# Cross and local attention in one program block, with the local input prepared in the last cross batch

## The chip, the core and the metric

The kernel runs on one core of a Trainium2 chip. The core has five engines with queues of their own: TensorE (PE in the profile; PEld is its weight load), VectorE (DVE), ScalarE (ACT), GpSimd (POOL) and SyncE (SP, which issues most DMAs here). Each engine works its queue in order, and they meet by semaphores. The metric is the device time of one execution in microseconds, lower is better.

## The reference

A gated layer of two parts on x (4 batches of 1024 rows of 256), cut to what matters:

```
x1  = x + tanh(g_xattn) * xattn(layernorm(x), context)   # 16 heads of 64, context of 77 rows of 192
n1  = layernorm(x1)
y   = layernorm(n1) * ln_w + ln_b
z   = x1 + tanh(g_ffn) * local(y)        # 8 heads of 64, windows of 64 rows, each with its two neighbour windows
s   = n1 . rt_q , n1 . rt_kv             # routing scores: 50 steps of an iteration, the best 128 and 256 rows
out = z + tanh(g_ffn) * (heavy(n1) for the 128 chosen rows, null_q for the others)
```

The parts that the change touches are cross attention, local attention and the start of the routing.

## The kernel before

Rows are worked in 32 tiles of 128, eight to a batch. Three program blocks follow each other, and at the end of each all engines meet.

**Cross attention.** The context's keys and values are projected once for all batches (L425), head pair by head pair, K and V in turn; keys go into KBD, in which the two heads of a pair stand on different rows and columns with zeros between (128 rows by 154 columns). From it and WqT, G is made for each batch (L440), so that scores are h times G; from the values and Wo, U is made (L494), so that the output is probabilities times U. G, U, h and the probabilities are split into a high and a low part (hi by ACT, lo by DVE as the difference) and multiplied in three passes (L478 scores, L510 output). The loop over a batch has ten steps t: step t turns the probabilities of tile t-2 (L464), scores tile t, turns the next h (L447), fills U (t = 0, 1) or the next batch's G (t = 8, 9), and multiplies tile t-2 by U. DVE does the maxima, the low parts, x1 (L377), its statistics (L382) and the routing products (L340), the reciprocal of the sums (L396) and the next normalise (L321). POOL multiplies the probabilities by the reciprocals (L202) and adds the bias to x (L199). On ACT, DVE and PE batches 0 to 2 are a loop and batch 3 is written out; on POOL all four are a loop.

**Local attention.** Its block begins with constants and small loads, the split of the weights Wst into Whi (ACT, L734) and Wlo (POOL, L691), the reciprocal roots of the variances, the first routing steps (scores folded by a matmul, L1113, their maxima, L1116 to L1118, a first guess and one sum, L1123), and the first four rows y, normalised, turned (L1135), scaled and split into ysplit. Then each batch projects q, k and v in 24 groups of six matmuls (L1173), twelve for its first four tiles, and scores, weighs and multiplies by windows; routing sums (L1123) and the next batch's first rows stand between. Batches 0 and 1 are a loop on ACT, DVE and PE, 2 and 3 written out.

**Heavy attention** for the chosen rows is a third block, which the change does not touch.

## Time and profile before

| what | value |
|---|---|
| median of 3 runs (lowest, highest) | 943.16 us (934.75, 944.9) |
| the profiled execution, its span | 945.87 us, 944.0 us |
| busy: PE, PEld | 837.7 us (89%), 726.8 us (77%) |
| busy: DVE, ACT, POOL | 515.0 us, 530.9 us, 255.5 us |
| mean granted clock of PE | 0.96 |

The span runs from the first to the last instruction; the rest of the execution's time lies around it. Cross attention reaches to about 376 us, local attention to about 840, and heavy attention to the end. A busy share is a mean over all of this, and says little on one place.

### The profile page before, as it was taken

To read this page: it belongs to the slowest core of one execution; us is meant where nothing else is said; L and a number is where in the kernel's file an instruction comes from. 1 tells how busy PE (TensorE), PEld (TensorE's weight loads), DVE (VectorE), ACT (ScalarE), POOL (GpSimd) and SP (SyncE) were. 2 spreads that over 40 slices of the span, in tenths; PEclk is the share of its full clock that TensorE was granted. 3 is DMA by queue.
4 is the path that set the end of the run, shared out by engine and by line. 5 is a ranking of instruction groups with operands and counts; after the bars stand their busy time and mean duration, and the time that the engine had idled before them with its cause. 6 is when DMAs were issued, how large, how long until landed. Compare 5 with 4: busy or idle time off the path is not lost. (4 is left out here: it accounts for less than half of the span.)

```text
span 944.0 us, 20296 instructions
## 1 busy us (share of the span) xinstructions
PE 837.7 (89%) x7222; PEld 726.8 (77%) x7222; DVE 515.0 (55%) x1453; ACT 530.9 (56%) x2093; POOL 255.5 (27%) x207
## 2 busy tenths in 40 slices
PE   4889998998999996498999989999899898969996
PEld 3679987997998896277787777887788677856774
DVE  2557667676766565643345334453775635543553
ACT  2677757857785883446564447555564256623332
POOL 3023312322331332302441123401342015652000
PEclk9999999999999999599999989999999889989998
DMA  9501100010000001100011000100011003220000
GB/s 267 186 21 35 35 24 17 28 44 2 34 34 23 23 29 40 51 2 1 18 36 41 1 1 29 41 23 1 7 36 52 1 1 129 69 65 10 6 6 12
DMA packets 31685, 34.93 MB, mean 37 GB/s; under 512 B 4144, under 2 KB 29808, under 8 KB 31600
## 3 DMA queue, kind: packets, MB, share of 16 engines
q1 hardware_dynamic: 29920, 30.80, 10.0%
q0 software_dynamic: 960, 2.62, 0.9%
q8 instruction: 51, 0.84, 0.4%
q10 hardware_dynamic: 720, 0.39, 0.2%
q14 instruction: 34, 0.28, 0.1%
HBM read 16.50 MB, written 13.11 MB: 31 GB/s over the span
## 5 line engine op out<-in xcount | busy, mean ns | idle before, releaser
L276 ACT ACTIVATE cross_probs<-psum,cross_mx 128x77 f32<-128x77 f32 x512 | 159.3, 362 | 57.3 <-DVE cross_mx L355 57.2
L711 POOL TENSOR_TENSOR window_E<-window_E,window_wrc 128x768 f32<-128x768 f32 x64 | 92.6, 1466 | 270.3 <-DVE window_wrc L1081 263.6
L202 POOL TENSOR_TENSOR cross_probs<-cross_probs,cross_rc 128x1232 f32<-128x1232 f32 x32 | 72.3, 2261 | 230.9 <-DVE cross_rc L396 230.9
L276 ACT ACTIVATION_READ_ACCUMULATOR cross_probs<-psum,cross_mx 128x1 f32 x512 | 124.6, 243 | 0.0
L779 ACT ACTIVATE window_E<-psum,window_wmx 128x192 f32<-128x192 f32 x256 | 104.0, 442 | 32.4 <-DVE window_wmx L1027 32.4
L510 PE MATMUL psum<-cross_Uhi,cross_pThi 128*128 128x256 f32 x320 | 93.1, 291 | 7.7 <-DVE cross_pTlo L363 7.7
L510 PE MATMUL psum<-cross_Uhi,cross_pTlo 128*128 128x256 f32 x320 | 90.5, 283 | 0.0
L510 PE MATMUL psum<-cross_Ulo,cross_pThi 128*128 128x256 f32 x320 | 90.5, 283 | 0.0
L1173 PE MATMUL psum<-window_ysplit,window_Whi 128*128 128x512 f32 x256 | 80.4, 421 | 4.9 <-DVE window_ysplit L852 2.6
L510 PEld LDWEIGHTS psum<-cross_Uhi,cross_pThi 128*128 128x128 f32 x320 | 60.9, 190 | 9.5 <-issue 6.7
L1027 DVE TENSOR_REDUCE window_wmx<-psum 128x4 f32<-128x768 f32 x64 | 58.2, 951 | 16.3 <-PE psum L1211 15.2
L792 ACT ACTIVATE window_wpT<-psum 128x512 f32<-128x512 f32 x64 | 34.8, 594 | 55.1 <-PE psum L1247 55.1
L1266 PE MATMUL psum<-window_WoT,window_OT 128*128 128x256 f32 x256 | 62.4, 387 | 3.7 <-ACT window_lnc L740 2.1
L1173 PEld LDWEIGHTS psum<-window_ysplit,window_Whi 128*128 128x128 f32 x256 | 48.8, 199 | 16.1 <-DVE window_ysplit L852 3.0
L510 PEld LDWEIGHTS psum<-cross_Ulo,cross_pThi 128*128 128x128 f32 x320 | 61.0, 191 | 0.0
L510 PEld LDWEIGHTS psum<-cross_Uhi,cross_pTlo 128*128 128x128 f32 x320 | 60.9, 190 | 0.0
L779 ACT ACTIVATION_READ_ACCUMULATOR window_E<-psum,window_wmx 128x1 f32 x256 | 58.7, 229 | 0.0
L265 ACT ACTIVATE cross_pThi<-psum 128x512 fp32r<-128x512 f32 (+1 forms) x96 | 44.4, 555 | 22.5 <-PE psum L464 22.5
L478 PE MATMUL psum<-cross_Ghi,cross_hThi 128*128 128x462 f32 (+1 forms) x192 | 54.5, 365 | 1.0 <-DVE cross_hTlo L328 1.0
L377 DVE SCALAR_TENSOR_TENSOR cross_x1b<-psum,all_tg,all_XR 128x256 f32<-128x256 f32 x32 | 15.5, 484 | 72.6 <-PE psum L510 72.6
L355 DVE TENSOR_REDUCE cross_mx<-psum 128x6 f32<-128x462 f32 (+1 forms) x96 | 52.3, 576 | 5.0 <-PE psum L478 5.0
L1266 PEld LDWEIGHTS psum<-window_WoT,window_OT 128*128 128x128 f32 x256 | 46.3, 191 | 10.0 <-ACT window_OT L810 2.5
(247 smaller groups left out, 1998.7 us busy)
## 6 DMA issues: line engine op xcount, KB each, us to landing
all_XR<-x SPq DMA_DIRECT2D x4, 1024.0 KB, 13.0
x_rows<-cross_x1b SPq DMA_DIRECT2D x32, 128.0 KB, 1.7
all_XR<-cross_x1b SPq DMA_DIRECT2D x32, 128.0 KB, 2.0
z_rows<-all_XR SPq DMA_DIRECT2D x32, 128.0 KB, 1.7
out<-window_outb SPq DMA_DIRECT2D x32, 128.0 KB, 1.7
window_Wst<-WqkvT SPq DMA_DIRECT2D x1, 1536.0 KB, 6.2
cross_WqT<-xWqT SPq DMA_DIRECT2D x1, 1024.0 KB, 18.0
cross_Wo<-xWo SPq DMA_DIRECT2D x1, 1024.0 KB, 11.8
```

What stands on the lines that cost most here:

```text
L202: pool.tensor_tensor(pr, pr, cols(rc[:, t % 2], M), ALU.mult).then_inc(probs_made, 1)
L265: act.activation(pThi[:, 512 * j:512 * j + w], banks_p[j][:, 0:w], ACT.Copy).then_inc(phi_made, 1)
L276: ins = act.activation(probs[:, t % 4, at], banks_s[j][:, M * hd - c0:M * (hd + 1) - c0], ACT.Exp, bias=mx[:, t % 2, hd:hd + 1], accum_out ...
L355: dve.tensor_reduce(mx[:, t % 2, c0 // M:c1 // M], banks_s[j][:, 0:c1 - c0].rearrange("p (h m) -> p h m", m=M), AX_X, ALU.max, negate=True ...
L478: ins = pe.matmul(banks_s[j][:, 0:c1 - c0], hh[:, t % 2, P * c:P * (c + 1)], g[:, c, c0:c1], start=(n == 0), stop=(n == len(passes) - 1))
L510: ins = pe.matmul(bank_o[:, 0:C], pt[:, P * q:P * (q + 1)], uu[:, q], start=(q == 0 and n == 0), stop=(q == KT - 1 and n == 2))
L711: pool.tensor_tensor(e, e, cols(rc[:, t % 2, 4 * g:4 * g + 4], 3 * W), ALU.mult).then_inc(probs_made, 1)
L779: ins = act.activation(E[:, t % 3, h], head_bank(h), ACT.Exp, bias=mx[:, t % 2, h:h + 1], accum_out=sm[:, t % 2, h:h + 1])
L792: act.activation(pT[:, 4 * g:4 * g + 4].rearrange("p h n -> p (h n)"), ps[4 + g], ACT.Copy).then_inc(pT_made, 1)
L1027: dve.tensor_reduce(mx[:, t % 2].rearrange("p (g i j) -> p g j i", i=2, j=2)[:, g], k["psum"][:, 2 * g:2 * g + 2, 0:6 * W].rearrange("p j ...
L1173: ins = pe.matmul(group_bank(n)[:], lhs, rhs, start=(q == 0), stop=(q == len(passes) - 1))
L1266: ins = pe.matmul(bank_o[:, 0:C], OT[:, P * p:P * (p + 1)], WoT[:, p], start=(p == 0), stop=(p == HP - 1))
```

## The change

1. The blocks of cross and local attention become one: their parts follow each other on each engine, and no barrier stands between. What the first local rows need (statistics, y, yT, the first half of ysplit, small weights, constants) is allocated from the start, in a class LocalInput, and its steps are methods that both parts call.
2. In the last cross batch ACT makes Whi in eight pieces, one a step; POOL makes Wlo in eight pieces behind its products; DVE makes the local roots of the first 24 tiles at t = 1, and normalises, scales and splits the first four local rows at t = 7, 8, 9; PE turns them at t = 8, 9.
3. In local batch 0 the routing's first steps, which stood before all projections, stand between them, and the last eight tiles' roots come first on DVE. Batch 0 is written out on ACT, DVE and PE, and with it batch 1.
4. The opening: K is projected first, then G of batch 0, then V; 24 transposes of the identity stand on PE ahead of K. The loads are in another order, and only tiles 0 to 15 are measured before the first score; 16 to 31 are measured in cross batch 0, two a step, which is written out on DVE.
5. KBD goes: G is made of 32 matmuls of 64 rows and 77 columns instead of 16 of 128 rows and 154. POOL copies the keys of the next batch into KN at t = 2.
6. Reciprocal roots in both parts are made on DVE alone, by a bit estimate and three Newton steps, without Ln and Exp on ACT.

```diff
+def rsqrt_newton(dve, out, a, tmp, sem, n):
+    dve.tensor_scalar(out.bitcast(I32), a.bitcast(I32), -0.5, RSQRT_BITS, ALU.mult, ALU.add).then_inc(sem, 1)
+    for m in range(3):
+        dve.wait_ge(sem, n + 3 * m + 1)
+        dve.tensor_tensor(tmp, out, out, ALU.mult).then_inc(sem, 1)
+        dve.wait_ge(sem, n + 3 * m + 2)
+        dve.scalar_tensor_tensor(tmp, tmp, -0.5, a, ALU.mult, ALU.mult).then_inc(sem, 1)
+        dve.wait_ge(sem, n + 3 * m + 3)
+        dve.scalar_tensor_tensor(out, tmp, 1.5, out, ALU.add, ALU.mult).then_inc(sem, 1)
...
+    def weight_low(self, pool, n):
+        w, hi, lo = self.weights(n)
+        pool.wait_ge(self.whi_made, n + 1)
+        pool.tensor_tensor(lo, w, hi.bitcast(F32), ALU.subtract).then_inc(self.wlo_made, 1)
...
         def sync(sp):
...
+            load_x(0, x_first)
             sp.dma_start(WqT[:], d["xWqT"].rearrange("(k p) n -> p k n", p=P)).then_inc(wq_loaded, 16)
+            sp.dma_start(Wkv[:, 1], d["xWv"].rearrange("(k p) n -> p k n", p=XKC)).then_inc(v_loaded, 16)
+            load_x(1, x_second)
             sp.dma_start(Wo[:], d["xWo"].rearrange("(k p) n -> p k n", p=P)).then_inc(wo_loaded, 16)
+            for q in range(2, B):
+                load_x(q, x_rest)
...
         def gpsimd(pool):
...
                     pool.tensor_tensor(pr, pr, cols(rc[:, t % 2], M), ALU.mult).then_inc(probs_made, 1)
+                    if t == 2 and not last:
+                        pool.wait_ge(g_mult, GN * (b + 1))
+                        pool.tensor_copy(KN[:], KH[:, :, bass.ds(b + 1, 1), :].rearrange("p x o m -> p x (o m)")).then_inc(kn_made, 1)
+                    if last:
...
+                        li.weight_low(pool, t)
...
         def vector(dve):
+            dve.wait_ge(x_first, 16)
+            for i in range(TB):
+                measure(i)
             for n in range(GN):
                 low_g(-1, n)
+            dve.wait_ge(x_second, 16)
+            for i in range(TB, 2 * TB):
+                measure(i)
+            deviations(0)
             normalise(0, 0)
...
+                    if last and t == 1:
+                        li.deviations(dve, 0, 0, (B - 1) * TB)
+                    if last and t == TB - 1:
+                        dve.wait_ge(li.loaded, 16 * 7)
+                        li.normalise(dve, 0, 0)
+                        li.normalise(dve, 0, 1)
...
+                        if first:
+                            if u == 0:
+                                dve.wait_ge(x_rest, 16 * (B - 2))
+                            measure(2 * TB + 2 * u)
+                            measure(2 * TB + 2 * u + 1)
+                            if u == TB - 1:
+                                deviations(1)
                         dve.wait_ge(pv_done, i + 1)
...
         def tensor(pe):
...
+            for _ in range(24):
+                pe.transpose(ps[7][:, 0:P], ident[:], ident[:])
+            pe.wait_ge(k_loaded, 16 * 2)
             for p in range(XP):
+                project(0, p, ps[p])
+            def make_g(b, c):
+                for p in range(XP):
+                    for j in range(2):
+                        rows, bank = slice(XD * j, XD * (j + 1)), g_bank(b, 4 * c + 2 * (p // 4) + j)
+                        keys = KH[rows, p, 0] if type(b) is int else KN[rows, p]
+                        ins = pe.matmul(bank[:, M * (p % 4):M * (p % 4 + 1)], WqT[rows, p, P * c:P * (c + 1)], keys,
+                                        start=True, stop=True)
...
+            for c in range(CC):
+                make_g(-1, c)
+            pe.wait_ge(v_loaded, 16)
+            for p in range(XP):
+                pe.wait_ge(g_lo, p + 1)
+                project(1, p, v_bank(p))
...
+                    if last and t >= TB:
+                        if t == TB:
+                            pe.wait_ge(exp_made, 3 * NT)
+                        for m in range(2):
+                            li.turn(pe, 0, 2 * (t - TB) + m)
...
                 for n in range(GH):
                     project(n)
+                    if first and n == 1:
+                        pe.wait_ge(k["cross_x1"], NT)
                     if n % 2 == 1 and n < 8:
+                        li.turn(pe, b, HB + n // 2)
+                    if first and n == 3:
+                        fold_scores()
+                    if first and n == 4:
+                        turn_maxima()
+                    if first and n == 5:
+                        spread_maxima()
+                    if first and n == 7:
+                        update(-1, first_total)
...
-            with pe.Fori(0, ROUTED) as b:
+            batch_row(0, "descend", first=True)
+            with pe.Fori(1, ROUTED) as b:
                 batch_row(b, "descend")
```

What stands on PE between the last cross product and the first local projections, before (L510 is the last cross product, L83 and L1109 the jumps from block to block, L1305 the entry of the loop, L1113 to L1123 the routing's first matmuls, L1135 the turns of the first four rows, L1173 a projection):

```order
L510 MATMUL psum<-cross_Uhi,cross_pTlo 128x256
L83 UNCONDITIONAL_BRANCH
L1109 UNCONDITIONAL_BRANCH
L1113 MATMUL psum<-window_fold,window_SM 128x64
L1116 MATMUL psum<-all_ident,window_own_max 1x128
L1118 MATMUL psum<-window_one,window_maxes 128x1
L1135 MATMUL psum<-all_ident,window_y 128x128 x4
L1123 MATMUL psum<-window_part,window_blocks 128x1
L1135 MATMUL psum<-all_ident,window_y 128x128 x4
L1305 UNCONDITIONAL_BRANCH
L1305 ISA
L1173 MATMUL psum<-window_ysplit,window_Whi 128x512 x2
```

The same place on PE in the changed kernel (L684 is the last cross product, L1268 a projection, L173 the turn of the fifth row, local_y):

```order
L684 MATMUL psum<-cross_Uhi,cross_pTlo 128x256
L1268 MATMUL psum<-local_ysplit,window_Whi 128x512 x2
L1268 MATMUL psum<-local_ysplit,window_Wlo 128x512 x2
L1268 MATMUL psum<-local_ysplit,window_Whi 128x512 x4
L1268 MATMUL psum<-local_ysplit,window_Wlo 128x512 x2
L1268 MATMUL psum<-local_ysplit,window_Whi 128x512 x2
L173 MATMUL psum<-all_ident,local_y 128x128 x2
```

The four first turns and the routing matmuls no longer stand ahead of the projections; two groups of projections follow the last cross product, then the turn of the fifth row, and the routing's matmuls come later among the groups.

DVE in the last cross batch at t = 1, in the changed kernel (L460 is the low part of h, L137 to L92 the local roots, L445 the low parts of U, L557 the reciprocal of the sums):

```order
L460 TENSOR_TENSOR cross_hTlo<-psum,cross_hThi 128x256
L137 TENSOR_SCALAR local_wLA<-all_MV 128x24
L138 TENSOR_SCALAR local_wLA<-all_MV 128x24
L140 TENSOR_TENSOR local_wLA<-local_wLA,all_MV 128x24
L85 TENSOR_SCALAR local_RR<-local_wLA 128x2x24
L88 TENSOR_TENSOR local_wLB<-local_RR 128x2x24
L90 SCALAR_TENSOR_TENSOR local_wLB<-local_wLB,local_wLA 128x2x24
L92 SCALAR_TENSOR_TENSOR local_RR<-local_wLB,local_RR 128x2x24
...
L445 TENSOR_TENSOR cross_Ulo<-psum,cross_Uhi 128x512 x2
L557 RECIPROCAL cross_rc<-cross_sm 128x16
```

Before, the low parts of U followed the low part of h at once; now the 13 instructions of the local roots (the last three stand three times) are between them.

## Rows read from the trace of the kernel before

**Rows 1.** The page, 40 slices of the span: PE's busy tenths and its granted clock.
```profile
PE   4889998998999996498999989999899898969996
PEclk9999999999999999599999989999999889989998
```
**Rows 2.** Windows: stretch, then busy us (instructions) of PE, PEld, DVE, ACT, POOL, PEclk, DMA share, GB/s.
```profile
378.00:400.00 22.00, 8.30 (x25) 5.78 (x26) 15.01 (x36) 10.24 (x16) 7.26 (x2) 0.50 0.19 55
```
**Rows 3.** Timeline of PE at the opening: start, us, engine, line, operation, count, idle before.
```profile
12.92 20.19 PE L425 MATMUL psum<-cross_ctx,cross_Wkv 96*128 96x308 f32 x64 [12.92 <-DMA cross_Wkv<-xWv]
...
39.15 1.05 PE L440 MATMUL psum<-cross_KBD,cross_WqT 128*128 128x154 f32 x6 [3.16 <-DVE cross_Glo L318]
...
44.14 0.68 PE L478 MATMUL psum<-cross_Ghi,cross_hThi 128*128 128x462 f32 x2 [1.02 <-DVE cross_hTlo L328]
```
**Rows 4.** DMA issues, 0 to 34 us: KB and us to landing; and SP's issue of Wk.
```profile
cross_WqT<-xWqT SPq DMA_DIRECT2D x1, 1024.0 KB, 18.0
...
cross_Wkv<-xWk SPq DMA_DIRECT2D x1, 768.0 KB, 8.0
...
1.22 0.43 SPq L152 DMA_DIRECT2D cross_Wkv<-xWk  x1
```
**Rows 5.** Timeline of DVE at the opening: one tile's statistics, two dependent steps of a root.
```profile
25.26 0.43 DVE L302 BATCH_NORM_STATS2 cross_bst<-all_XR 128x6 f32<-128x256 f32 x1 [2.72 <-DMA all_XR<-x]
25.61 0.17 DVE L295 BATCH_NORM_AGGREGATE all_MV<-cross_bst 128x2 f32<-128x6 f32 x1
...
36.92 0.19 DVE L521 TENSOR_TENSOR cross_LB<-cross_LC 128x32 f32<-128x32 f32 x1 [4.92 <-ACT cross_LC L247]
37.15 0.19 DVE L523 TENSOR_TENSOR cross_LB<-cross_LB,cross_LA 128x32 f32<-128x32 f32 x1
```
**Rows 6.** Timeline of PE from the last cross product to the first local scores.
```profile
381.48 0.69 PE L1113 MATMUL psum<-window_fold,window_SM 128*128 128x64 f32 x2 [8.41 <-DVE window_SM L867]
...
396.25 1.22 PE L1173 MATMUL psum<-window_ysplit,window_Whi 128*128 128x512 f32 x2 [2.56 <-DVE window_ysplit L852]
...
412.92 0.63 PE L1173 MATMUL psum<-window_Wlo,window_ysplit 128*128 128x512 f32 x2
...
414.32 0.63 PE L1173 MATMUL psum<-window_Wlo,window_ysplit 128*128 128x512 f32 x2
...
417.50 1.16 PE L1204 MATMUL psum<-window_KT,window_QT 64*128 64x128 f32 x16 [0.69 <-ACT window_V L766]
418.59 0.27 PE L1214 MATMUL psum<-window_masked,window_ones 64*64 64x64 f32 x2
```
**Rows 7.** Timeline of DVE and POOL in the same stretch.
```profile
375.90 0.24 DVE L407 TENSOR_SCALAR all_sraw<-cross_sb 128x8 f32<-128x8 f32 x2
...
382.65 6.65 POOL L691 TENSOR_TENSOR window_Wlo<-window_Wst,window_Whi 128x3072 fp32r<-128x3072 f32 x1 [5.12 <-ACT window_Whi L734]
...
383.99 5.38 DVE L878 COPY window_maxes<-window_maxes 1x128 f32<-1x128 f32 x1
```
**Rows 8.** Windows after the 3.16 us gap of rows 3.
```profile
40.30:41.50 1.20, 1.20 (x7) 1.20 (x6) 0.64 (x1) 0.50 (x1) 0.00 (x0) 0.50 0.44 123
...
43.50:44.50 1.00, 0.36 (x2) 0.35 (x3) 0.50 (x2) 0.98 (x3) 0.00 (x0) 0.96 0.00 0
```
**Rows 9.** Timeline of PE: one half refill of G, in cross batch 0.
```profile
120.39 2.27 PE L440 MATMUL psum<-cross_KBD,cross_WqT 128*128 x16
```
**Rows 10.** Timeline of DVE and PE, last cross batch, steps t = 1 and 2.
```profile
308.19 0.42 DVE L328 TENSOR_TENSOR cross_hTlo<-psum,cross_hThi 128x256 fp32r<-128x256 f32 x1 [1.36 <-ACT cross_hThi L239]
...
310.29 1.31 PE L464 MATMUL psum<-all_ident,cross_probs 128*128 128x128 f32 x10 [1.41 <-DVE cross_Ulo L313]
```
**Rows 11.** Timeline of DVE: one normalise of a looped batch, one of the last.
```profile
62.89 2.47 DVE L321 TENSOR_SCALAR cross_h<-all_XR,all_MV,all_RS 128x256 f32 x1
...
312.78 0.32 DVE L321 TENSOR_SCALAR cross_h<-all_XR,all_MV,all_RS 128x256 f32<-128x256 f32 x1
```
**Rows 12.** Timelines: DVE at cross batch 0's end, PE at the jump to local batch 1.
```profile
126.32 0.48 DVE L377 SCALAR_TENSOR_TENSOR cross_x1b<-psum,all_tg,all_XR 128x256 f32<-128x256 f32 x1 [1.54 <-PE psum L510]
...
510.45 0.73 PE L1173 MATMUL psum<-window_ysplit,window_Whi 128*128 128x512 f32 x2 [1.60 <-issue]
```

More of the change, by code:

```diff
@@ L1005, in batch_row @@
                 for t in range(HB, TB):
[L1006 removed]
+                    li.scale_shift(dve, b, t)
                     if t + 2 < TB:
[L1008 removed]
+                        li.normalise(dve, b, t + 2)
                     if t > HB:
[L1010 to L1011 removed]
+                        li.low(dve, b, t - 1)
+                    if first and t == HB:
+                        own_maxima()
+                    if first and t == HB + 1:
+                        row_maxima()
+                        first_guess()
+                    if first and t == HB + 2:
+                        first_sum(0)
+                li.low(dve, b, TB - 1)
+                if first:
+                    renew(1)
+                    for q in range(4):
+                        dve.wait_ge(k["cross_stored"][q], 32 * (NT // 4 + 1))
                 if stage == "name":
```

658 lines of the change are left out of this document (339 added, 319 removed).

## The prediction

> **What bounds the kernel now.** I read the page's slices first, then the timeline of each place where TensorE (PE) is thin, engine by engine, then the order of the instructions before and after. In the slices PE is at 80 to 100% nearly everywhere; it is thin in the first, in two late ones that the change leaves alone, and in slices 16 and 17, the last of them the only one where the granted clock shows 5 [rows 1]. Inside the cross batches and the local batches PE is the bound, so an edit there pays only if it shortens PE's queue or a wait in it. The change works on the two thin places. At the opening PE's first matmul starts at 12.92 us and the first score at 44.14 [rows 3]. Between cross and local attention PE's last cross product ends at 373.07 (381.48 less the 8.41 of idle before it), the first local projection starts at 396.25 and the first local score at 417.50 [rows 6]; from 378 to 400 PE is busy 8.30 us of 22, at a granted clock of 0.50, the lower level of 1.2 GHz [rows 2]. These two stretches, 44 and 44 us long, are what there is to win.
>
> **Opening.** Now K, V and G follow each other, V stands on the way to G, and G waits for its own banks. After the change the K weights need only what stood ahead of them before: issued at 1.22 us, they took 8.0 us to land [rows 4], so K can start at 9.2. K is half of the 64 records that took 20.19 us [rows 3]: 10.1 us at that mean, about 8.4 if the 24 transposes put ahead of it have brought PE to its upper clock. So K ends between 17.6 and 19.3. WqT is now third of the large loads instead of sixth; it took 18.0 us from issue when 4.8 MB were to come by then, and now has 3.0 MB [rows 4], so an estimate in proportion is 13 to 17 us: not late. G: 32 matmuls of 64 rows and 77 columns, each two records, 64 in all. The trace has no such matmul. Nearest is the local score, also 64 rows with the two halves of the rows in turn: 16 records from 417.50 to its next line at 418.59, 68 ns each [rows 6]. The G of before took 2.27 us for 16 records, 142 ns each [rows 9]. I take 68, since what sets it there (64 rows, alternate halves, different banks) is the same: 4.4 us; the other end is 9.1. G is done at about 23, its low parts a microsecond later. VectorE (DVE) then measures eight more tiles, 0.43 + 0.17 us each [rows 5], 4.8 us, and makes the reciprocal roots in 11 dependent steps of 0.23 us (the distance of two such steps [rows 5]), 2.5 us; V (8.4 to 10.1 us on PE) runs beside this. From there to the first score are a normalise, two transposes, and the 1.02 us that PE waited for the low part [rows 3]: 2.1 us together. That makes 33 to 36; I take 34.5, so **9.6 us** are won, bounds 7 to 11. The Ln and Exp table loads of ScalarE (ACT) go away here, but they were beside the G work.
>
> **Between cross and local.** Weights, the first four rows, constants and small loads now lie in the last cross batch, and PE goes from its last cross product straight into a projection. What is late next is the fifth row: DVE must first finish the last x1 row (its tail ends at 376.1 [rows 7]), then 13 root steps for the last eight tiles, 3.0 us, two products and a normalise, about 0.9 (an estimate). So the fifth row is there at 380.1, while PE has done two projections of 1.40 us each (412.92 to 414.32 is six matmuls, one group [rows 6]) by 375.9: PE waits about 4.2 us, for all that is queued behind that transpose. A gap of 3.16 us earlier in the trace [rows 3] was followed by a stretch at 0.50 that was over at 43.5 [rows 8], some 3.2 us, of which half, 1.6 us, is lost; I count that once here. PE's sum is then 373.07 + 12 x 1.40 + 1.0 for four transposes (what 396.25 to 417.50 leaves after the groups and the slow stretch) + 1.5 for four small routing matmuls (0.69 a pair when cold [rows 6]) + 4.2 + 1.6 + 2.0 for waits on the routing chain, whose Ln and Exp now stand between ACT's evacuations (three times the 0.69 us that PE waited for ACT at that place [rows 6]) = 400.2. The first local score moves from 417.50 to 400.2: **17.3 us** won, bounds 13 to 20. In it the one copy of 128 numbers that took 5.38 us, and ended with GpSimd's (POOL's) 6.65 us product [rows 7], has no such product beside it any more.
>
> **Smaller gains.** Local batch 0 and 1 were a loop and are now written out: PE's jump back cost 1.60 us of nothing but issue [rows 12], so **1.6**. DVE's cross batch 0 is written out too. In the looped batches the normalise after a reciprocal came a tenth of a microsecond later than in the written-out last batch and stood 2.47 us beside POOL's product instead of 0.32 [rows 11], twice in each looped batch, six such rows in all; batch 0 should go the way of the last: **2.6** (bounds 0 to 4.3).
>
> **What it costs.** (a) At the end of cross batch 0 DVE gets two more measured tiles (1.2 us) and the second eleven steps (2.5). It had 1.54 us of idle there [rows 12], and its next batch starts on what it ends late: **2.2** lost, bounds 0 to 3. (b) In the last cross batch 13 steps stand between the low part of h (308.19) and the two low parts of U for which PE already waited 1.41 us at 310.29 [rows 10]: 3.0 us straight on PE's path, and the gap of 4.4 us then is longer than the one that was followed by half clock, so another 1.6: **4.6**, bounds 1 to 5. (c) The refills of G, six halves in cross batches 0 to 2: 32 records each for the 16 of before. At 68 ns they take 2.2 us against 2.27: **0**; at 142 ns they take 4.5, 13.6 us in all. (d) The eight weight pieces: each takes POOL an eighth of 6.65 us [rows 7], and ACT no more, in tiles in which both wait for DVE; the local rows in DVE's queue stand ahead of waits for PE's product. I count **1.0** for DVE steps that meet POOL, bounds 0 to 2.2. Its small loads follow x on SP's queue, long before their use; WoT goes out only with the last cross product, 27 us ahead of its first use. The barrier between the blocks falls in the gap already counted.
>
> A place where the Trainium skill bears on (d): the 5.38 us copy and the 2.47 us normalise each lasted as long as a POOL product [rows 7, 11]. The Trainium skill, SBUF — State Buffer, section "SBUF: two separate sides", says that DVE and GpSimd share a port pair that one of them holds for a whole instruction, while the other waits. The trace agrees in these two rows; by this rule the split of the weights on POOL is no free work, and it is the second rival below.
>
> **Sum.** 9.6 + 17.3 + 1.6 + 2.6 - 2.2 - 4.6 - 0 - 1.0 = 23.3 us. The profiled execution took 945.87 us (944.0 of span and 1.87 around it); it becomes 922.6. The median of the runs shown is 943.16, 2.7 lower, which gives 919.9: I say **920**. Timed runs of before lie between 934.75 and 944.9, so about 1% is what a measurement of this kernel can tell from no change.
>
> **Rivals.** First, the routing chain holds PE link by link: each of fold, two turns of maxima, and the first update stands in PE's queue between projections, and each may wait for DVE or ACT. For it: the chain took from 381.48 to 396.25 before, with little of PE in it [rows 6], and a PE that stops and goes stayed at 0.50 all that time [rows 2]. Against: between two links there is now a projection of 1.40 us or more, and the copy is no longer held. If the lower clock lasted for six groups, 8.4 us more: 928, up to 932 with the chain's waits; chance 0.17.
>
> Second, port collisions: each weight piece holds DVE for its whole length, eight times 0.83 us and some 0.6 for null (an estimate, by its 256 columns to 3072), 7.3 instead of the 1.0 I count, at the normalise in batch 3 that PE waits for: 926; chance 0.08. Against it, in the tiles where both were written out the normalise came first [rows 11].
>
> Third, slower than before: the 64-row matmuls of G do not run side by side, and each record takes its own time. Place: six refills and the opening, 256 records. Above 68 ns, each 10 ns more costs 2.6 us, so from about 160 ns the change loses; at 284 ns, twice G's records of before, it is 55 us, some 975. Against it stands the score row; for it, that its columns are 77 and not 128, so that what is not column time weighs more. At 142 ns it is 18 or 19 us, some 938, within 1% of before. Chance of slower 0.05, of the middle 0.04.
>
> Fourth, the change does not do what it says: the prepared rows push the cross batch's end by as much as they save, since DVE works them between two waits of PE; then 13 us of the 17.3 are lost: 933. DVE had idle time before x1 in each of these tiles, so 0.03.
>
> Fifth, better: the roots hide in DVE's idle time and no clock falls: 4.6 + 1.6 + 2.2 come back, 911; chance 0.08.
>
> **How the numbers follow.** The forecast (914 to 925) has 0.55. The range must leave out no more than 0.2: I set it from 909 to 933, which takes in the first two rivals, the better case and the bounds of the opening and the gap, and leaves out the two cases of G. Faster by over 1%, that is below 933.7: 0.89; within 1%: 0.06; slower by over 1%: 0.05.
>
> **What will show it.** In the changed profile: first cross score at 33 to 36 us; G's 64 records at the opening in 4.4 us, 2.2 us for each refill; the first looped normalise of 2.47 us only from batch 1 on; PE waiting about 4 us for U's low part in the last cross batch, with 0.50 behind it; PE going from its last cross product into a projection at once, stopping after two of them for the fifth row for about 4 us; 27 us from last cross product to first local score, where 44 stood. I am wrong if G's records take over 100 ns, if the clock stays low through the first local projections, or if the local batches, which are the same work, come out longer.

## The result, and the profile after

The changed kernel takes 911.85 us in the median of 4 runs (906.06 to 916.1), beside 939.27 for the kernel before (934.75 to 944.9, 4 runs): a ratio of 0.9691, with a 95% interval of 0.9649 to 0.9732, which is 25 to 33 us less. Timed again later, it gave 915.34 (907.42 to 921.61, 6 runs) against 942.36, 0.9709 (0.9657 to 0.976). (These ratios, like those of the experiments, are of the fast runs alone and are not the quotient of the two medians.) The forecast was 920 with a range of 909 to 933; 911.85 lies in the range, below the narrower 914 to 925 that had a chance of 0.55, and 915.34 lies in both. The profiled execution took 916.1 us (a span of 914.3) where 945.87 (944.0) stood.

In the slices of the changed kernel (the busy share of TensorE and its granted clock), no slice of the cross part and none at its end is thin any more; [rows 1] had one at the opening and two between cross and local.

```profile
PE   8999989998999898898999989998999899968996
PEclk9999999999999999898999999999999999979998
```

The rest is read in TensorE's timeline, place by place: start, length, line, operation, count, and in brackets the idle time before it and what ended it. "Half clock" is the lower of the two levels of the granted clock, shown as 0.50. The opening, for [rows 3]:

```profile
8.52 10.25 PE L580 MATMUL psum<-cross_ctx,cross_Wkv 96*128 96x308 f32 x32 [1.59 <-DMA cross_Wkv<-xWk]
19.38 3.80 PE L596 MATMUL psum<-cross_KH,cross_WqT 64*128 64x77 f32 x64 [0.61 <-ACT cross_KH L351]
23.11 8.56 PE L580 MATMUL psum<-cross_ctx,cross_Wkv 96*128 96x308 f32 x32
32.23 0.41 PE L604 MATMUL psum<-all_ident,cross_h 128*128 128x128 f32 x2 [0.56 <-ACT cross_vT L374]
33.66 0.77 PE L648 MATMUL psum<-cross_Ghi,cross_hThi 128*128 128x462 f32 x2 [1.01 <-DVE cross_hTlo L460]
```

The first score starts at 33.66 us, not at 44.14. K starts when its weights land, G is 3.80 us long, V lies behind it. The last cross batch, for [rows 10]: TensorE's turn of the first probabilities and the start of the third score, and ahead of it the same microseconds on VectorE, first and last of the 13 root steps and the low parts of U behind them.

```profile
302.81 1.53 PE L629 MATMUL psum<-all_ident,cross_probs 128*128 128x128 f32 x10 [3.91 <-DVE cross_Ulo L445]
304.00 1.12 PE L648 MATMUL psum<-cross_Ghi,cross_hThi 128*128 128x462 f32 x2
```
```profile
298.22 0.42 DVE L460 TENSOR_TENSOR cross_hTlo<-psum,cross_hThi 128x256 fp32r<-128x256 f32 x1 [1.36 <-ACT cross_hThi L366]
298.56 0.17 DVE L137 TENSOR_SCALAR local_wLA<-all_MV 128x24 f32<-128x24 f32 x1
...
301.23 0.21 DVE L92 SCALAR_TENSOR_TENSOR local_RR<-local_wLB,local_RR 128x48 f32<-128x48 f32 x1
301.47 1.29 DVE L445 TENSOR_TENSOR cross_Ulo<-psum,cross_Uhi 128x512 fp32r<-128x512 f32 x2
```

TensorE waits 3.91 us where it waited 1.41, for U's low parts, and those stand behind the roots. The boundary, for [rows 6], on TensorE and then on VectorE:

```profile
366.82 0.28 PE L684 MATMUL psum<-cross_Uhi,cross_pTlo 128*128 128x256 f32 x1
366.94 0.64 PE L1268 MATMUL psum<-local_ysplit,window_Whi 128*128 128x512 f32 x2
...
373.80 0.66 PE L173 MATMUL psum<-all_ident,local_y 128*128 128x128 f32 x2 [3.89 <-issue]
374.11 1.20 PE L1268 MATMUL psum<-local_ysplit,window_Whi 128*128 128x512 f32 x2
...
379.37 0.33 PE L1218 MATMUL psum<-local_fold,local_SM 128*128 128x64 f32 x2
...
381.07 0.38 PE L1222 MATMUL psum<-all_ident,window_own_max 128*1 128x128 f32 x2
...
383.20 0.38 PE L1226 MATMUL psum<-local_one,window_maxes 1*128 1x1 f32 x2
...
393.36 0.90 PE L1299 MATMUL psum<-window_KT,window_QT 64*128 64x128 f32 x11 [0.73 <-issue]
```
```profile
370.22 0.17 DVE L137 TENSOR_SCALAR local_wLA<-all_MV 128x8 f32<-128x8 f32 x1
...
372.57 0.17 DVE L92 SCALAR_TENSOR_TENSOR local_RR<-local_wLB,local_RR 128x16 f32<-128x16 f32 x1
372.78 0.47 DVE L986 TENSOR_TENSOR local_SM<-all_sraw,local_RR 64x64 f32<-64x64 f32 x2
373.29 0.73 DVE L146 TENSOR_SCALAR local_y<-all_XR,all_MV,local_RR 128x256 f32<-128x256 f32 x2
```

TensorE goes from the last cross product into a projection with nothing between, stops after two for 3.89 us until the roots let the fifth row through, and then meets the fold and both turns of maxima without a wait. From the last product's end (367.10) to the first local score it is 26.26 us, where 44.4 stood. What follows the stop is slow for two projections: the windows of 373.80 us on (columns: window, its length, busy time of TensorE, its weight loads, VectorE, ScalarE and GpSimd, granted clock, DMA share, GB/s) show the lower level in the first two, a mean of 0.79 in the third, and the upper level after it.

```profile
373.80:376.00 2.20, 2.20 (x7) 1.81 (x8) 1.27 (x4) 0.00 (x0) 0.00 (x0) 0.50 0.26 88
376.00:378.00 2.00, 2.00 (x6) 1.62 (x5) 0.00 (x0) 0.90 (x2) 0.00 (x0) 0.50 0.00 0
378.00:380.00 2.00, 2.00 (x10) 1.62 (x10) 0.00 (x0) 0.65 (x2) 0.00 (x0) 0.79 0.00 0
380.00:383.00 3.00, 3.00 (x15) 1.96 (x14) 1.92 (x7) 0.96 (x3) 0.00 (x0) 1.00 0.00 0
```

Each stage is measured from its first score to the next stage's, in TensorE's timeline. The rows are named as the experiments below; after and after_again are two profiled executions of the changed kernel, before and before_again of the one before. Columns: start of the first cross score; cross batches 0, 1 and 2; the last from its first score to its last product; from there to the first local score; the rest of the span; mean granted clock of the execution as recorded.

| kernel | first score | 0 | 1 | 2 | last | gap | rest | clock |
|---|---|---|---|---|---|---|---|---|
| before | 44.14 | 81.97 | 83.46 | 83.42 | 80.07 | 44.44 | 526.5 | 0.960 |
| before_again | 42.87 | 82.00 | 83.47 | 83.42 | 80.05 | 43.59 | 520.2 | 0.969 |
| after | 33.66 | 80.96 | 84.91 | 83.50 | 84.07 | 26.26 | 520.9 | 0.966 |
| after_again | 33.59 | 79.39 | 84.91 | 83.54 | 84.96 | 26.22 | 520.9 | 0.966 |
| roots_later | 33.51 | 79.38 | 84.91 | 83.59 | 80.02 | 25.35 | 523.1 | 0.970 |
| row_first | 35.16 | 80.94 | 84.91 | 83.51 | 84.08 | 21.20 | 519.3 | 0.970 |
| g_apart | 33.01 | 80.64 | 85.52 | 84.76 | 84.18 | 25.52 | 519.0 | 0.975 |
| k_v_g | 33.29 | 80.92 | 84.98 | 83.51 | 84.06 | 26.42 | 519.1 | 0.970 |
| roots_b0_early | 35.10 | 81.43 | 82.95 | 83.51 | 85.18 | 26.41 | 519.0 | 0.966 |
| written_out | 31.88 | 79.38 | 82.09 | 80.15 | 83.76 | 26.44 | 518.9 | 0.973 |
| turn_in_v | 29.66 | 79.52 | 84.90 | 83.57 | 84.02 | 25.49 | 520.6 | 0.972 |
| all_edits | 31.53 | 80.03 | 80.16 | 80.15 | 79.68 | 21.21 | 522.2 | 0.973 |
| all_and_warm | 29.50 | 80.04 | 80.15 | 80.16 | 79.66 | 21.21 | 514.6 | 0.984 |
| warm_only | 31.93 | 79.39 | 84.97 | 83.52 | 84.09 | 26.31 | 521.0 | 0.970 |

Batch 0 lasts about 79.4 or about 80.9 according to the clock in its first score alone: 18 records in 5.18 us in one execution of the changed kernel and 3.62 in the other. The last batch differs in the same way, 84.07 and 84.96: the lower level at the wait for U set in earlier and lasted longer in the second execution.

### The profile page after: what moved, and what is told of

It is laid out like the page before. It is cut to its first block and busy times, and to the rows that moved or that the text cites. A ratio compares the mean times of both kernels' runs of the same rounds, so it can differ in the third digit from the quotient of the medians.

```text
span 914.3 us, 20083 instructions
## 1 busy us (share of the span) xinstructions
PE 836.4 (91%) x7374; PEld 728.4 (80%) x7374; DVE 515.4 (56%) x1496; ACT 521.5 (57%) x2092; POOL 254.6 (28%) x217
## 5 line engine op out<-in xcount | busy, mean ns | idle before, releaser
L684 PE MATMUL psum<-cross_Uhi,cross_pThi 128*128 128x256 f32 x320 | 93.3, 292 | 5.4 <-DVE cross_pTlo L499 5.4
L684 PE MATMUL psum<-cross_Ulo,cross_pThi 128*128 128x256 f32 x320 | 90.6, 283 | 0.0
L684 PE MATMUL psum<-cross_Uhi,cross_pTlo 128*128 128x256 f32 x320 | 90.6, 283 | 0.0
L684 PEld LDWEIGHTS psum<-cross_Uhi,cross_pThi 128*128 128x128 f32 x320 | 61.2, 191 | 7.2 <-issue 4.8
L684 PEld LDWEIGHTS psum<-cross_Ulo,cross_pThi 128*128 128x128 f32 x320 | 61.4, 192 | 0.0
L684 PEld LDWEIGHTS psum<-cross_Uhi,cross_pTlo 128*128 128x128 f32 x320 | 61.3, 192 | 0.0
L392 ACT ACTIVATE cross_pThi<-psum 128x512 fp32r<-128x512 f32 (+1 forms) x96 | 44.1, 548 | 17.6 <-PE psum L629 17.6
L648 PE MATMUL psum<-cross_Glo,cross_hThi 128*128 128x462 f32 (+1 forms) x192 | 52.5, 355 | 0.0
L648 PE MATMUL psum<-cross_Ghi,cross_hTlo 128*128 128x462 f32 (+1 forms) x192 | 52.1, 353 | 0.0
L499 DVE TENSOR_TENSOR cross_pTlo<-psum,cross_pThi 128x512 fp32r<-128x512 f32 (+1 forms) x96 | 51.3, 590 | 0.0
```

Of the source, the lines that this page charges most:

```text
L392: act.activation(pThi[:, 512 * j:512 * j + w], banks_p[j][:, 0:w], ACT.Copy).then_inc(phi_made, 1)
L499: dve.tensor_tensor(pTlo[:, at], banks_p[q][:, 0:w], pThi[:, at].bitcast(F32), ALU.subtract).then_inc(plo_made, 1)
L648: ins = pe.matmul(banks_s[j][:, 0:c1 - c0], hh[:, t % 2, P * c:P * (c + 1)], g[:, c, c0:c1], start=(n == 0), stop=(n == len(passes) - 1))
L684: ins = pe.matmul(bank_o[:, 0:C], pt[:, P * q:P * (q + 1)], uu[:, q], start=(q == 0 and n == 0), stop=(q == KT - 1 and n == 2))
```

## The experiments

**The first 24 tiles' roots elsewhere (roots_later).**

```diff
-                    if last and t == 1:
+                    if last and t == 4:
                         li.deviations(dve, 0, 0, (B - 1) * TB)
```

> The changed kernel with one edit: the 13 root steps of the first 24 tiles stand in the fifth tile of the last cross batch instead of the second. Theory: they alone made TensorE's wait for the low parts of U 3.91 us where 1.41 stood before, and the half clock behind it; then the wait is back at 1.4, the third score is back from 5.05 to 3.6 us, and from the batch's first score to its last cross product it takes 80.1 to 81.0 us for the 84.07 of the changed kernel; the span falls by 3 to 4 us, from 914.3 to about 911. Rival: the weight pieces on ScalarE and GpSimd hold that tile; then the wait stays over 3 us and the batch over 83.

The time is 0.9646 of before (0.9582 to 0.971). The wait is 1.41 us again, and the score behind it runs at full clock, 3.61 us for its 18 records:

```profile
298.67 1.31 PE L629 MATMUL psum<-all_ident,cross_probs 128*128 128x128 f32 x10 [1.41 <-DVE cross_Ulo L445]
299.74 0.68 PE L648 MATMUL psum<-cross_Ghi,cross_hThi 128*128 128x462 f32 x2
```

The last batch takes 80.02 us, the 80.07 of before, with all weight pieces and all four prepared rows still in it. So the roots alone were the cost, 2.5 us of wait and 1.5 of half clock, and the pieces and rows cost nothing that can be seen.

**The fifth row ahead of the last roots (row_first).**

```diff
-                if first:
-                    scores_of_rows()
                 li.normalise(dve, b, HB)
                 li.normalise(dve, b, HB + 1)
+                if first:
+                    scores_of_rows()
```

> The changed kernel with one edit: at the start of the local part VectorE normalises the fifth and sixth row ahead of the root steps of the last eight tiles, which these rows do not need. Theory: the 3.89 us for which TensorE stopped after two projections are the root steps; the stop falls to about 0.7, the half clock behind it goes, the fold of the routing scores waits about 0.5, and from the last cross product to the first local score it takes 21 to 22 us for 26.26. Rival: what the roots gave up is taken by the routing chain, which now starts later between TensorE's projections, link by link: 24 to 26 us, with waits ahead of the small products.

0.9635 of before (0.9578 to 0.9691). The stop is 0.82 us, no half clock follows it, and the gap is 21.20 us. The routing chain takes 0.17 of that back, in one wait:

```profile
372.23 0.41 PE L173 MATMUL psum<-all_ident,local_y 128*128 128x128 f32 x2 [0.82 <-issue]
...
375.51 0.39 PE L1218 MATMUL psum<-local_fold,local_SM 128*128 128x64 f32 x2
...
377.52 0.38 PE L1222 MATMUL psum<-all_ident,window_own_max 128*1 128x128 f32 x2 [0.17 <-DVE window_own_max L992]
```

The fifth row belongs to batch 0, whose roots are among the first 24: it never needed the last eight.

**G's halves one after the other (g_apart).**

```diff
-                for p in range(XP):
-                    for j in range(2):
+                for n in range(4):
+                    for p in range(4 * (n // 2), 4 * (n // 2) + 4):
+                        j = n % 2
```

> The changed kernel with one edit: the 64-row products of G no longer alternate between the upper and the lower half of the rows; all of one half come first, four by four. Theory: they were 59 ns a record because neighbours use different halves of the rows and run side by side; then a record takes about 118 ns, each refill of half of G 3.8 us instead of 1.94 from its start to what follows, the opening's G 7.5 instead of 3.73, and the whole is 14 to 16 us longer than the changed kernel, about 927. Rival: a product of 64 rows takes half the time by itself: no difference, 912.

0.9778 of before (0.9717 to 0.9839). Half a refill of G in the changed kernel, and then here:

```profile
187.07 2.01 PE L596 MATMUL psum<-cross_KN,cross_WqT 64*128 64x77 f32 x32
```
```profile
185.45 2.65 PE L597 MATMUL psum<-cross_KN,cross_WqT 64*128 64x77 f32 x32
```

83 ns a record instead of 63, and at the opening 4.66 us for 64 instead of 3.80. Neither side had it: the alternation is worth a quarter, not a half. Six halves of 0.63 us more (1.94 from start to next against 2.57) and 0.86 at the opening make 4.6 us; the stages show 4.0 of them, since batch 1 is longer by only 0.61. The times, 0.9778 for 0.9691 and 0.9709, would put it at 6 to 8 us, which their intervals do not settle. The third rival's mechanism is real, then, but its price is small: apart, half a refill is 2.57 us from start to next where 128 rows took 2.04 (120.39 [rows 9] to 122.43), some 3 us over the six. The edit also changes the order of the PSUM banks: the changed kernel alternates bank and half at once, this one writes four products into one bank. Which of the two makes the 20 ns isn't shown.

**The opening as K, V, G (k_v_g).** TensorE's queue below; ScalarE's and VectorE's, and the order of the loads, are turned with it.

```diff
-            for c in range(CC):
-                make_g(-1, c)
             pe.wait_ge(v_loaded, 16)
             for p in range(XP):
-                pe.wait_ge(g_lo, p + 1)
+                pe.wait_ge(kv_evac, (0, 1, 2, 6, 3, 4, 5, 7)[p] + 1)
                 project(1, p, v_bank(p))
...
+            for c in range(CC):
+                make_g(-1, c)
```

> The changed kernel with one edit: the opening goes K, V, G (loads in that order too) instead of K, G, V; the size of G's products stays. Theory of the prediction: the order matters, since V stands beside VectorE's measures and roots and G's low parts are made by then; with V ahead of G the low parts of G come last and the first score comes later than 36 us, where it came at 33.66. Rival: VectorE makes its roots beside V in either order, and the low part of the last piece of G is only 1.3 us behind the last product of G; then the first score comes at 32.5 to 34.5, the order is worth nothing by itself, and what the opening gained is due to the smaller G and to roots without tables.

0.968 of before (0.9609 to 0.9751), the first score at 33.29 us:

```profile
8.55 18.54 PE L580 MATMUL psum<-cross_ctx,cross_Wkv 96*128 96x308 f32 x64 [1.62 <-DMA cross_Wkv<-xWk]
27.70 3.80 PE L596 MATMUL psum<-cross_KH,cross_WqT 64*128 64x77 f32 x64 [0.61 <-ACT cross_vT L370]
...
33.29 0.68 PE L648 MATMUL psum<-cross_Ghi,cross_hThi 128*128 128x462 f32 x2 [1.42 <-DVE cross_hTlo L460]
```

My reason for the opening falls: putting G ahead of V is worth nothing by itself (K's loads still come first here). What was earned is read from these rows and [rows 3]: K starts 4.4 us earlier (8.55 for 12.92); K and V take 18.54 for 20.19 (18.86 in the second profile of before); and from V's end to the first score it is 6.2 us (27.09 to 33.29) where it was 11.0 (33.11 to 44.14). Together 10.9 us, all of it with V ahead of G.

**Batch 0's roots a tile earlier (roots_b0_early).**

```diff
-                            measure(2 * TB + 2 * u)
-                            measure(2 * TB + 2 * u + 1)
-                            if u == TB - 1:
+                            for m in range(3 * u, min(3 * u + 3, 2 * TB)):
+                                measure(2 * TB + m)
+                            if u == TB - 2:
                                 deviations(1)
```

> The changed kernel with one edit: in cross batch 0 the measures of the third and fourth batch's rows come three a tile instead of two, so that the last one and the eleven root steps stand one tile earlier, ahead of the batch's end by a tile. Theory: the eleven steps and two measures at the end of batch 0 are what made batch 1 longer (84.91 us from its first score to the next batch's, where 83.46 stood); then batch 1 is back at 83.4 to 83.9 and the wait of 0.86 ahead of its second score is gone, with batch 0 no longer by more than 0.5. Rival: the lateness comes from the written-out batch running into the loop of VectorE (its jump), and batch 1 stays at 84.5 to 85.

A single time of 915.39. Batch 1 is 82.95 us, below the 83.46 of before, and the wait ahead of its second score is gone; the row of the changed kernel, and then the one here:

```profile
123.54 0.68 PE L648 MATMUL psum<-cross_Ghi,cross_hThi 128*128 128x462 f32 x2 [0.86 <-DVE cross_hTlo L460]
```
```profile
124.24 0.77 PE L648 MATMUL psum<-cross_Ghi,cross_hThi 128*128 128x462 f32 x2
```

Batch 0 is 0.5 longer than one that begins at half clock too (81.43 for 80.96). The roots and the last measures at its end were the cost (the edit moves both), and 1.5 of 2.0 comes back.

**VectorE's cross batches all written out (written_out).**

```diff
-            with dve.Fori(1, B - 1) as b:
+            for b in range(1, B - 1):
                 batch_row(b, False, False)
```

> The changed kernel with one edit: VectorE's cross batches 1 and 2 are written out as well instead of looped. Theory: batch 0 lost its waits of 0.43, 0.71 and 0.73 us on TensorE because the normalise of a written-out batch starts ahead of GpSimd's product instead of beside it; then batches 1 and 2 lose theirs too: no normalise of 2.47 us is left, batch 2 goes from 83.50 to 81.0 to 81.8 us, batch 1 by the same amount less what the end of batch 0 costs it, 3.5 to 5 us in all. Rival: batch 0 lost them for another reason (its bias or its measures stand otherwise); then 83.5 stays and the long normalises stay.

0.965 of before (0.9603 to 0.9696). The normalise in batch 2, grouped by line (count, busy us, mean ns), in the changed kernel and then here:

```profile
L453 DVE TENSOR_SCALAR cross_h<-all_XR,all_MV,all_RS 128x256 f32 x8 | 7.0, 871 | 0.1
```
```profile
L453 DVE TENSOR_SCALAR cross_h<-all_XR,all_MV,all_RS 128x256 f32<-128x256 f32 x8 | 2.8, 347 | 0.0
```

The first long one of the changed kernel with GpSimd's product beside it, and the same two here:

```profile
136.29 2.47 DVE L453 TENSOR_SCALAR cross_h<-all_XR,all_MV,all_RS 128x256 f32 x1
136.36 2.25 POOL L323 TENSOR_TENSOR cross_probs<-cross_probs,cross_rc 128x1232 f32<-128x1232 f32 x1 [7.00 <-DVE cross_rc L557]
```
```profile
132.62 0.32 DVE L453 TENSOR_SCALAR cross_h<-all_XR,all_MV,all_RS 128x256 f32<-128x256 f32 x1
132.79 2.27 POOL L323 TENSOR_TENSOR cross_probs<-cross_probs,cross_rc 128x1232 f32<-128x1232 f32 x1 [7.00 <-DVE cross_rc L557]
```

Started 0.17 us ahead of the product, the normalise is short; 0.07 ahead, it lasts as long as the product. Batch 2 falls by 3.35 us and batch 1 by 2.82, more than batch 0 had shown. Besides the waits of 0.43, 0.71 and 0.72, the one ahead of the second tile's transpose shrinks from 1.40 to 0.64 us.

**The first row turned inside V (turn_in_v).** The roots of batch 0's rows alone are made ahead of G's low parts; the other eight rows' roots come behind the first score's inputs, and ScalarE's copy of h moves with the turn.

```diff
+            deviations(0)
+            normalise(0, 0)
+            normalise(1, 1)
             for n in range(GN):
                 low_g(-1, n)
...
                 project(1, p, v_bank(p))
+                if p == 5:
+                    pe.wait_ge(kv_evac, XP + 4)
+                    turn(0, 0)
```

> The changed kernel with one edit at the opening: the roots of batch 0's eight rows alone come ahead of G's low parts, and the first row is turned between V's sixth and seventh group, with the other eight rows measured behind. Theory: nothing but V then stands ahead of the first score; TensorE does not wait 0.56 and 1.01 us between V and the score, the score comes 0.1 to 0.4 us after V's end instead of 2.0, at 31.8 to 32.2 if K is as long as in the changed kernel, and without these two gaps it runs at full clock (3.6 us instead of 5.18), so that batch 0 is 79.4 us. Rival: the second eight measures then stand ahead of the first maxima on VectorE and batch 0 gives it back: over 80.5 us.

A single time of 909.56. The score follows V with no wait:

```profile
21.27 6.49 PE L583 MATMUL psum<-cross_ctx,cross_Wkv 96*128 96x308 f32 x24
27.59 0.38 PE L607 MATMUL psum<-all_ident,cross_h 128*128 128x128 f32 x2
27.82 2.24 PE L583 MATMUL psum<-cross_ctx,cross_Wkv 96*128 96x308 f32 x8
29.66 0.82 PE L653 MATMUL psum<-cross_Ghi,cross_hThi 128*128 128x462 f32 x2
```

K took 8.56 us here, so 1.7 of the 4.0 us are the clock's; 2.3 are the edit's (written_out, with K as long and the old opening, has its first score at 31.88). Batch 0 takes 79.52 us: the rival, over 80.5, did not come. That the full clock of the score is the edit's doing isn't shown: after_again, with both gaps, had it too.

**The kernel before, once more (before_again).**

> The kernel before, unchanged, profiled once more. Theory: the 3.8 us by which the last local batch was shorter in the profile of the changed kernel (17.27 us from its first to its second score against 13.43) are no effect of the change but a fall of the granted clock that differs from one execution to the next; then this place comes out anywhere from 13 to 17.5 us here, and cross batches and boundary as before within 0.3 us. Rival: the kernel before always loses them: 17.0 to 17.5 again.

A span of 935.6 us for 944.0, with the cross batches the same within 0.03. The first score comes 1.27 us earlier and the boundary is 0.85 shorter, more than the 0.3 expected. In the last local batch, first and second score:

```profile
750.00 1.16 PE L1204 MATMUL psum<-window_KT,window_QT 64*128 64x128 f32 x16
764.77 1.16 PE L1204 MATMUL psum<-window_KT,window_QT 64*128 64x128 f32 x16
```

14.77 us, where its first profile had 17.27 and both profiles of the changed kernel 13.43; roots_later, which does not touch this place, has 17.20 and g_apart 14.68. So the place comes and goes from execution to execution; it is no effect of the change that one could count on.

**All five, and a longer warm-up (all_edits, all_and_warm, warm_only).** The edits of roots_later, row_first, roots_b0_early, written_out and turn_in_v in one kernel; then also, and on the changed kernel alone:

```diff
-            for _ in range(24):
+            for _ in range(31):
                 pe.transpose(ps[7][:, 0:P], ident[:], ident[:])
```

> The changed kernel with five of the edits tried alone: the first 24 tiles' root steps in the fifth tile of the last cross batch, the fifth and sixth row ahead of the last roots, batch 0's measures three a tile, VectorE's cross batches all written out, the first row turned inside V. Theory: each works on its own wait, so the terms add: first score at 29.5 to 31.5, batch 0 about 79.9, batch 1 about 80.2, batch 2 80.15, last batch to its last cross product 79.6 to 80.1, then 21.2 to the first local score, and 518 to 521 for the rest; a span of 888 to 894 with the clock's luck, 890 to 896 as a time. Rival: what was a wait on one engine becomes one on the next (the root steps in the fifth tile meet the measures' absence, or the maxima come late), and half of the sum is lost: 900.

> The five edits together, with 31 transposes ahead of K instead of 24, so that TensorE does not stand still for 1.5 us before the keys' weights land. Theory: this gap is what half clock followed in K in the changed kernel (10.25 us instead of 8.56); with it filled K takes 8.56 in each execution, and the first score comes at 29.5 to 30. Rival: the clock does not depend on this gap; K is 8.56 or 10.25 by chance as before, and the extra transposes cost up to 0.2 us.

> The changed kernel with one edit: 31 transposes ahead of K instead of 24. Theory: the gap ahead of K is what lets the clock fall in K in some executions; with it filled K takes 8.56 us, and on average about 1 us of time is gained (K took 10.25 us in some profiles and 8.56 in others with the same gap). Rival: the five edits with the longer warm-up were 6 us faster than without; if the warm-up does that by itself, through fewer falls of the clock later on, the time is 5 us or more under that of the changed kernel in the same call.

> The changed kernel, unchanged, profiled and timed once more beside the one above. Theory: span times mean clock, which was 906.2 and 906.6 us in the two profiles of the kernel before, is 883 us again, and cross batches and the boundary are those of its first profile within 0.3 us but for falls of the clock; only the falls differ. Rival: the gain of the first profile held 4 to 7 us of luck, and the time comes out at 914 to 918.

The five take 894.22 us, 0.9533 of before (0.9492 to 0.9574), with each stage where its own edit had put it: the terms add. With the longer warm-up 887.99, 0.9464 (0.9414 to 0.9514), the best of all. In both runs with it K took 8.56 us:

```profile
1.54 6.30 PE L585 MATMUL psum<-all_ident 128*128 128x128 f32 x31 [1.54 <-POOL all_ident L294]
8.48 8.56 PE L580 MATMUL psum<-cross_ctx,cross_Wkv 96*128 96x308 f32 x32 [0.64 <-DMA cross_Wkv<-xWk]
```

With 24 transposes K took 8.56 in some executions and 10.25 to 11.94 in others, so two runs are not proof. By itself the warm-up gave 913.43 beside 915.34 for the changed kernel, timed together with it (ratios 0.9705 and 0.9709): within their intervals, so its 6 us beside the five edits stay open. That 915.34 also falls in the bounds (914 to 918) of the rival of after_again, by which the gain first measured held some luck; the cross batches and the boundary of its profile agree with the first but for falls of the clock. The cross part of the two profiles with the five edits is the same from the first score on; they differ by 2.0 at the opening and 7.6 after the first local score, in the clock.

## Why the prediction was right, point by point

| step | forecast | measured, first profiles | second profiles | from (first profiles) |
|---|---|---|---|---|
| opening | +9.6 | +10.5 | +9.3 | 44.14 to 33.66 |
| batch 0 written out | +2.6 | +1.0, with 1.6 of half clock in the first score | +2.6 | 81.97 to 80.96 |
| (a) roots at the end of batch 0 | -2.2 | -1.45 | -1.4 | 83.46 to 84.91 |
| (b) 13 root steps ahead of U | -4.6 | -4.0 | -4.9 | 80.07 to 84.07 |
| (c) refills | 0 | 0 | 0 | batch 2, 83.42 to 83.50 |
| (d) weight pieces, ports | -1.0 | 0 | | roots_later, 80.02 to before's 80.07 |
| cross to local | +17.3 | +18.2 | +17.4 | 44.44 to 26.26 |
| jump of local batch 0 | +1.6 | +1.3, not firm | +4.7, not firm | 111.61 to 110.32 |

In the first profiles these give 25.4 us to the end of local batch 0, where 23.3 were forecast; the second local batch, the same work, adds 0.25. The other 4 us of the profile's 29.7 lie in the last local batch and behind it, which the change leaves alone: there the kernel before took 66.06 us from the first to the last score in its first profile and 62.04 in its second, the changed kernel 62.11 and 62.12. From the last local batch's first score to the end it is 192.7 us at a mean clock of 0.923 and 185.6 at 0.961 before, 188.6 and 188.7 at 0.946 after: times the clock, 178 us in all four. So these 4 us are the clock's. In the second profiles the same part runs the other way, and the whole is 22.1 us (935.6 to 913.5). The forecast took the first profile of before as a fixed base. Its mean clock of 0.960 is 75 us recorded at the lower level (944.0 x 0.040 x 2); the second profile had 58, the changed kernel 62. That, and 2.1 us of terms, is why the profiled execution is 916.1 and not 922.6: most terms came within 1 us (batch 0 lost 1.6 more to half clock, and the jump is not firm), and how near the whole comes is in part the luck of the clock.

The jump's row is not firm. TensorE's idle of 1.60 us at the jump [rows 12] (1.74 in the second profile) has no counterpart in the changed kernel, as forecast. But the stretch that it ends took 111.61 and 114.96 us before, and 107.46 to 112.11 in the changed kernel and its variants, by the clock in it. Times the clock it is 110 before and 107 after, so it lost some 3 us; what the rest is, no run shows.

**The opening** is right in its timetable and wrong in reason. K's start (9.2, measured 8.52), its end (17.6 to 19.3, measured 18.77), G's end (23, measured 23.18) and the first score (34.5, measured 33.66) came as added up; G's 68 ns were 59. "V stands on the way to G" was the step that failed: with V back on the way (k_v_g) the first score comes no later. The earlier K, the faster K and V and the shorter way through G bring the 10 us. The prediction also put the table loads for Ln and Exp "beside the G work". In the kernel before they stood ahead of its low parts, as a row of ScalarE (a second load, as long, starts at 35.37) and one of VectorE show:

```profile
33.82 1.28 ACT L245 ACT_TABLE_LOAD   x1
```
```profile
38.47 1.56 DVE L318 TENSOR_TENSOR cross_Glo<-psum,cross_Ghi 128x462 fp32r<-128x462 f32 x3
```

VectorE stood still for 4.92 us until Exp was done (36.92 [rows 5]), made G's low parts behind the roots, and TensorE waited 3.16 us for those (39.15 [rows 3]). No run takes out the tables, the smaller G or the transposes alone, so how the 10 us divide among them is read from rows and not tested.

**Batch 0** went as argued: its normalise is never longer than 0.45 us, and the first of 2.47 us is in batch 1, at 136.29, beside GpSimd's product. written_out shows the cause by taking it away in the other two. The Trainium skill, SBUF — State Buffer, section "SBUF: two separate sides", lets one of the two engines hold their shared ports for a whole instruction; the 2.47 us beside a product of 2.25 agree with it, and a tenth of a microsecond in the start of one decides who waits. (By the trace's start times the normalise that waited began 0.07 us ahead of the product; the short ones began 0.16 or 0.17 ahead.)

**Costs (a) and (b)** lay where they were put: (b) is shown by moving its roots alone, (a) by moving its roots with the last measures. For (b) the wait is 2.5 us longer rather than 3.0, and the half clock behind it cost 1.5 where 1.6 were counted, and 2.4 in the second profile.

**The boundary**: the stop of 3.89 us was forecast as 4.2, and after it TensorE ran two projections at the lower level, 5.2 us for 3.0, so 2.2 where 1.6 were counted. The step that was mis-sized is the 2.0 us for waits on the routing chain: there was none. The 3.89 us belonged to an order that nothing required, which the prediction took for given.

**The rivals.** The routing chain did not hold TensorE link by link, even where it was started later (row_first, 0.17 us). Port collisions of the weight pieces cost nothing. The third, with G's halves not side by side, would have cost some 3 us against before (g_apart), not 18 or 55. The fourth did not come: with the rows in it the last batch is as long as before (roots_later). The better case came true in its amount, about 911, but not for its reason: neither roots nor clock were hidden.

## What to carry to other kernels

When work is moved into the cover of another stage, follow the short dependent chains rather than the large pieces: here eight weight pieces and four rows were free, and 13 steps that took 2.9 us in all, ahead of something that TensorE waits for, cost 4 us, until they stood three tiles later. Ask of each row which numbers it really needs before placing the chain that makes them. Stages that are measured from one fixed instruction to the next in the trace settle terms of 1 us that times with an interval of 4 us cannot, as long as the granted clock in them is the same: local batch 0, the same work, took from 107.46 to 112.11 us.

## What the runs showed of the hardware

The granted clock is a part of the time that differs from execution to execution of the same program. Span times mean clock is 906.2 and 906.6 us for the two profiles of before (944.0 x 0.960, 935.6 x 0.969), 883.2 and 882.4 for the two of the changed kernel (914.3 and 913.5 x 0.966), 870.8 and 871.1 with the five edits and with the warm-up besides: spans of the kernel before that lie 8 us apart agree within 1 us by it. It is no measure of what the change saved, for two reasons. It counts a microsecond of idle at the lower clock as half, and TensorE stood so for much of the boundary before [rows 2]. And the clock is not on record for the first microseconds (up to 19.7 in the first profile of before, 6.8 in that of the changed kernel), which count as 1.00. Two windows of the kernel before, ahead of 19.7 us and behind it, both shown as 1.00:

```profile
16.00:19.20 3.20, 3.20 (x7) 2.02 (x6) 2.97 (x14) 1.98 (x4) 0.00 (x0) 1.00 1.10 347
...
22.00:33.20 11.20, 11.11 (x43) 7.79 (x41) 7.25 (x38) 7.02 (x18) 0.00 (x0) 1.00 0.78 247
```

The same records of K and V start 0.51 us apart in the first and 0.26 in the second, so the first ran at the lower level. The transposes show the same: in the changed kernel they start 0.21 us apart; with 31 of them (warm_only) it is 0.11 from 7.1 us on, and the records of K behind them start 0.26 apart at once.

The same gaps can be followed by half clock or not: 0.56 and 1.01 us ahead of the first score were followed by it in the first profile of the changed kernel (5.18 us for the score), 0.56 and 1.02 were not in the second (3.62). What decides it, no run shows.

Products of 64 rows on alternate halves took 63 ns a record against 83 one half after the other. The Trainium skill, TensorEngine Tiling (Array Packing), section "Overview", speaks of up to twice the speed for contractions of 64 rows or fewer; these runs show 1.3 times for 77 columns in float32, with the banks alternating as well as the halves.
